# Expert rows transposed by DMA in 16-bit planes, with the first tile of a pass prepared one pass earlier

## What was changed

The normalised rows are stored in DRAM as two planes of 16-bit words: the 512 low halves of a row and then its 512 high halves. ScalarE makes the planes in the start-up with two copies for a block. A gathered tile is transposed by one DMA on the queue of SyncE, from one SBUF tile of 128 x 1024 16-bit words to another. ScalarE joins the two transposed planes into fp32 words with two copies, copies these into p_y, from which VectorE takes the low part as before, and rounds them into the high part; TensorE's four transposes of a tile are gone. The first tile of a pass is gathered, transposed and joined in the pass ahead (for pass 0 behind step 0). The gather of the third tile moves ahead in GpSimd's order, some weight loads wait for another signal, the stores of rows in the start-up are put in another order, and in step 0 ScalarE does the exponentials ahead of the rounding of the expert weights.

```diff
+JOIN_STEP = {2: 1, 5: 2}
...
-    xn_rows = nc.dram_tensor("xn_rows", (ROWS + P, DM), fp32, kind="Internal").ap()
+    xn_rows = nc.dram_tensor("xn_rows", (ROWS + P, 2 * DM), u16, kind="Internal").ap()
...
+        planes = [sb(f"planes{i}", [P, 2 * DM], u16) for i in range(2)]
+        xgT_planes = planes[0][:, :].rearrange("p (a c) -> p a c", c=P)
...
             def xn_store(t):
-                sp.wait_ge(ln_xn, t + 1)
-                sp.dma_start(xn_rows[t * P:(t + 1) * P, :], ring[:, t % 4, :]).then_inc(xn_kept[t % 4], 16)
+                sp.wait_ge(planes_made, 2 * t + 2)
+                sp.dma_start(xn_rows[t * P:(t + 1) * P, :], planes[t % 2][:, :]).then_inc(xn_kept[t % 4], 16)
...
-            def v_load(g, b):
+            def rows_transposed(c):
+
+                sp.dma_start(xgT_planes, xg[:, XG_BUF[c], :].bitcast(u16), transpose=True).then_inc(xt_in, 16)
+
...
                     sp.dma_start(dst[:, h, :, 1, :], rows[:, h, :, :]).then_inc(v_in[b], 16)
                     sp.dma_start(dst[W:P, h, :, 0, :], rows[0:W, h, :, :]).then_inc(v_in[b], 16)
+                    for c in arriving[:len(arriving) * h]:
+                        sp.wait_ge(xg_in[c], g * (16 * XG_BUF.count(c)) + 16)
                     sp.dma_start(dst[0:W, h, 1:TB, 0, :], rows[W:P, h, 0:TB - 1, :]).then_inc(v_in[b], 16)
+                if 0 in arriving:
+                    rows_transposed(0)
...
-            sp.dma_start(xn_rows[ROWS:ROWS + P, :], y[:, :]).then_inc(pad_kept, 16)
-            xn_store(0)
-            xn_store(1)
-            xn_store(2)
-            xn_store(3)
+            sp.dma_start(xn_rows[ROWS:ROWS + P, :], y[:, :].bitcast(u16)).then_inc(pad_kept, 16)
             pre_load("q1", w_split, pre_count("v0"))
             pre_load("k", w_split, pre_count("v2"))
             pre_load("q0", v_split, pre_count("v3"))
-            for n in range(4):
-                v_store(n)
-            xn_store(4)
-            xn_store(5)
+            v_store(0)
+            v_store(1)
+            xn_store(0)
+            v_store(2)
+            xn_store(1)
+            v_store(3)
             v_store(4)
             v_store(5)
+            xn_store(2)
+            xn_store(3)
+            v_store(6)
+            v_store(7)
+            xn_store(4)
+            v_store(8)
+            xn_store(5)
+            v_store(9)
             xn_store(6)
             xn_store(7)
-            for n in range(6, NV):
+            for n in range(10, NV):
                 v_store(n)
             sp.wait_ge(consts, 1)
             for b in range(NB):
                 for s in range(VS):
                     sp.wait_ge(v_kept[s], 32 * (NV // VS) * (b + 1) // NB)
-                v_load(0, b)
+                v_load(0, b, ((), (0, 1))[b])
             sp.wait_ge(routed, 1)
 
...
-                    sp.wait_ge(w_split, split_count(g, prev[-1], last) if prev else NF + g * NC)
+                    if name == "e1b":
+                        sp.wait_ge(x_joined, tile(g, 0) + 1)
+                    elif name == "q0":
+                        sp.wait_ge(x_joined, tile(g, 1) + 1)
+                    else:
+                        both = {"e1a": "e0b", "k": "o1"}.get(name)
+                        sp.wait_ge(w_split, split_count(g, both or prev[-1], last) if prev else NF + g * NC)
...
                         src = we[bass.ds(e, 1), :, half * 1024:(half + 1) * 1024].rearrange("o p n -> (o p) n")
                         sp.dma_start(stage[:, s, :], src).then_inc(w_in[s], 16)
+                        if name == "e1b":
+                            rows_transposed(1)
...
                                          ).then_inc(be_in, 16)
                     else:
                         sp.dma_start(slot_of(name), att[name](g + 1 if name in FIRST else g)).then_inc(w_in[s], 16)
+                        if name == "q0":
+                            rows_transposed(2)
...
-            def gather(g, c):
-
-                pool.wait_ge(y_added, 16 * (NZ - MP + 1) + g * (16 * MP) + 16 * c)
-                pool.wait_ge(x_mm, tile(g, 0) if c < 2 else tile(g, 1))
+            def gather(g, c, first=False):
+
+                if not first:
+                    pool.wait_ge(y_added, 16 * (NZ - MP + 1) + g * (16 * MP) + 16 * c)
+                    pool.wait_ge(x_joined, tile(g, 0) if c < 2 else tile(g, 1))
                 held()
                 nc.gpsimd.tensor_copy(idx[c][:, :], slot_token[:, bass.ds(g * MP + c, 1)]).then_inc(idx_done, 1)
                 pool.wait_ge(idx_done, tile(g, c) + 1)
                 held()
-                nc.gpsimd.indirect_dma_start(xg[:, XG_BUF[c], :], None, xn_rows,
+                nc.gpsimd.indirect_dma_start(xg[:, XG_BUF[c], :].bitcast(u16), None, xn_rows,
                                              bass.IndirectOffsetOnAxis(ap=idx[c][:, 0:1], axis=0)
                                              ).then_inc(xg_in[XG_BUF[c]], 16)
...
             def a_pass(g, last):
-                gather(g, 0)
                 gather(g, 1)
-                for name in ("e0a", "e0b", "o0", "o1"):
+                for name in ("e0a", "e0b"):
+                    lo(name, split_count(g, name, last))
+                if not last:
+                    gather(g, 2)
+                for name in ("o0", "o1"):
                     lo(name, split_count(g, name, last))
                 add(g, 0)
                 for name in ("e1a", "e1b"):
                     lo(name, split_count(g, name, last))
                 if not last:
-                    gather(g, 2)
-                if not last:
                     for name in FIRST:
                         lo(name, split_count(g, name))
                 add(g, 1)
                 if not last:
+                    gather(g + 1, 0)
                     for name in ("e2a", "e2b"):
                         lo(name, split_count(g, name, last))
                     add(g, 2)
 
+            gather(0, 0, True)
             with pool.Fori(0, G - 1) as g:
                 a_pass(g, False)
...
+            def planes_of(t):
+
+                act.wait_ge(ln_xn, t + 1)
+                if t >= 2:
+                    act.wait_ge(xn_kept[(t - 2) % 4], 16 * ((t - 2) // 4 + 1))
+                halves = ring[:, t % 4, :].bitcast(u16).rearrange("p (n h) -> p n h", h=2)
+                for h in range(2):
+                    nc.scalar.copy(planes[t % 2][:, h * DM:(h + 1) * DM], halves[:, :, h]).then_inc(planes_made, 1)
...
             v_hi_half(0)
             root(1)
             v_hi_half(1)
+            planes_of(0)
             v_hi_half(2)
             x_hi_half(2)
             x_hi_half(3)
+            planes_of(1)
             v_hi_half(3)
             root(2)
             v_hi_half(4)
             v_hi_half(5)
             hi("k", pre_arrived("k"))
+            planes_of(2)
             x_hi_half(4)
             x_hi_half(5)
+            planes_of(3)
             v_hi_half(6)
             v_hi_half(7)
             hi("q0", pre_arrived("q0"))
             x_hi_half(6)
             x_hi_half(7)
+            planes_of(4)
             hi("q1", pre_arrived("q1"))
             v_hi_half(8)
+            planes_of(5)
             v_hi_half(9)
...
-            def rows_hi(g, s, last):
-
-                if tile_at(X_STEP, s, last) is not None:
-                    act.wait_ge(x_mm, tile(g, X_STEP[s]) + 1)
-                    nc.scalar.copy(xgT[0][:, :, :].rearrange("p k c -> p (k c)"), p_y[:, :]).then_inc(x_hi, 1)
...
-                        for name in FIRST[1:]:
-                            hi(name, arrived(g, name))
-                    if s not in X_EARLY:
-                        rows_hi(g, s, last)
...
+            whole = planes[1][:, :].bitcast(fp32)
+
+            def rows_joined(g, c, last):
+
+                act.wait_ge(xt_in, g * (16 * MP) + 16 * (c + 1))
+                joined = planes[1][:, :].rearrange("p (a c h) -> p a c h", a=KC, h=2)
+                nc.scalar.copy(joined[:, :, :, 0], xgT_planes[:, 0:KC, :]).then_inc(x_low, 1)
+                act.wait_ge(x_low, g * MP + c + 1)
+                if c == 1 and not last:
+                    act.wait_ge(xg_in[XG_BUF[2]], g * 32 + 32)
+                nc.scalar.copy(joined[:, :, :, 1], xgT_planes[:, KC:2 * KC, :]).then_inc(x_joined, 1)
+
+            def rows_hi(g, c):
+
+                act.wait_ge(x_joined, tile(g, c) + 1)
+                nc.scalar.copy(p_y[:, :], whole)
+                nc.scalar.copy(xgT[0][:, :, :].rearrange("p k c -> p (k c)"), whole).then_inc(x_hi, 1)
...
+                                                 accum_out=rsum[:, s % 2, c:c + 1])
+                    e.then_inc(p_exp, 1)
+                if s == 0:
+                    act.wait_ge(y_mm, tile(g, 0))
+                    for name in ("e0a", "e0b"):
+                        hi(name, arrived(g, name, last))
+                for half, i in mine[ahead:]:
+                    item(g, half, i)
+                if s == 4 and not last:
+                    for name in FIRST[1:]:
```

(97 more changed lines are left out.)

## The program it belongs to

```python
def reference(L0_attn_x, L0_attn_wq, L0_attn_wk, L0_attn_wv, L0_attn_wo, L0_ffn_W_gate, L0_ffn_b_gate, L0_ffn_W_e, L0_ffn_b_e):
    ...
        D_MODEL = 512
        N_Q = 32
        N_KV = 8
        HD = 128
        SLIDE = 64
        ...
            s = jnp.einsum('bhgnd,bhmd->bhgnm', qg, k) * scale
            i = jnp.arange(N)[:, None]
            j = jnp.arange(N)[None, :]
            mask = j <= i
            if slide > 0:
                mask = mask & (i - j < slide)
            s = jnp.where(mask[None, None, None], s, jnp.asarray(-jnp.inf, s.dtype))
            p = jax.nn.softmax(s, axis=-1)
            o = jnp.einsum('bhgnm,bhmd->bhgnd', p, v)
        ...
    def _L0_ffn_ref(x, W_gate, b_gate, W_e, b_e):
        ...
        logits = x @ W_gate + b_gate
        _, top_idx = jax.lax.top_k(logits, TOP_K)
        y_all = jax.nn.relu(jnp.einsum('bsd,edh->bseh', x, W_e) + b_e)
        y = jnp.take_along_axis(y_all, top_idx[..., None], axis=2)
        return y.mean(axis=2)
    x = L0_attn_x
    xn = _layernorm(x, axis=-1)
    x = x + _L0_attn_ref(xn, L0_attn_wq, L0_attn_wk, L0_attn_wv, L0_attn_wo) + _L0_ffn_ref(xn, L0_ffn_W_gate, L0_ffn_b_gate, L0_ffn_W_e, L0_ffn_b_e)
    return x
```

## Where the time went without the edit

| what | before |
|---|---|
| median of 3 executions | 672.26 us (670.34 to 674.33) |
| the profiled execution | 673.71 us, span 672.0 us |
| TensorE matmul busy | 662.5 us, 99% |
| VectorE, ScalarE, GpSimd busy | 396.7, 342.3, 304.1 us |
| chain that ended last | TensorE 95%, DMA 2%, VectorE 2% |
| mean DMA traffic | 147 GB/s |
| expert weight load, 512 KB | 4.6 us from issue to landing (median) |
| mean granted TensorE clock | 0.997 |

### One profiled run, no edit

How to read it: one execution, slowest core, us unless ns; L and a number is a source line. 1 busy time by engine, 2 the same in 40 slices (tenths; PEclk the granted TensorE clock), 3 DMA queues, 4 the chain that set the end, 5 groups by cost and what they waited for, 6 DMA issues and landing times.

```text
span 672.0 us, 11365 instructions
## 1 busy us (share of the span) xinstructions
PE 662.5 (99%) x3584; PEld 568.2 (85%) x3584; DVE 396.7 (59%) x770; ACT 342.3 (51%) x894; POOL 304.1 (45%) x282
## 2 busy tenths in 40 slices
PE   7999999999999999999999999999999999999997
PEld 6788888888888888888888888888888888888886
DVE  5747267643765367643775367644675367644775
ACT  3241266634773367534763367535763376534643
POOL 4082155622582255622581256622581256522625
PEclk8999999999999999999999999999999999999999
DMA  8677855417370555427370546327370546327225
GB/s 291 226 268 264 222 196 155 123 31 224 107 213 11 120 188 174 103 35 231 112 202 6 128 180 183 94 43 236 105 201 0 149 159 187 90 47 233 62 71 196
DMA packets 64865, 98.56 MB, mean 147 GB/s; under 512 B 5840, under 2 KB 36560, under 8 KB 64848
## 3 DMA queue, kind: packets, MB, share of 16 engines
q1 hardware_dynamic: 59072, 83.92, 39.6%
q0 software_dynamic: 5776, 14.42, 10.4%
HBM read 77.09 MB, written 21.23 MB: 146 GB/s over the span
## 4 chain that ended last, share of the span: by engine, by line
PE 95%; DMA 2%; DVE 2%; ACT 0%; SPq 0%; issue 0%; DVEq 0%; ACTq 0%
PE p_item L1009 33%; PE p_out L1144 17%; PE p_y L1009 10%; PE p_out L1150 9%; PE p_o L1009 7%; PE p_scores L1190 5%; PE p_pt L1203 5%; PE p_item L1052 4%; PE p_scores L1192 3%; PE p_y L1216 1%; DMA v_rows<-qT_lo 1%; DMA stage<-in_wkv 1%; PE p_scores L1089 1%; PE p_y L1144 0%; DVE w_e_lo L740 0%; PE p_y L1100 0%
## 5 line engine op out<-in xcount | busy, mean ns | idle before, releaser
L430 POOL TENSOR_TENSOR w_e_lo<-stage,w_e_hi 128x1024 fp32r<-128x1024 f32 x47 | 120.3, 2761 | 103.6 <-ACT w_e_hi L562 103.6
L667 ACT ACTIVATE ring<-ring,nmax 128x96 f32<-128x96 f32 x256 | 92.9, 365 | 28.2 <-DVE nmax L952 27.9
L1009 PE MATMUL p_item<-xT_hi,w_q_hi 128*128 128x512 f32 x256 | 103.6, 405 | 0.0
L1144 PE MATMUL p_out<-w_o_hi,oT_hi 128*128 128x512 f32 x252 | 100.8, 400 | 0.0
L1009 PE MATMUL p_item<-xT_hi,w_q_lo 128*128 128x512 f32 x256 | 100.2, 391 | 0.0
L1009 PE MATMUL p_item<-xT_lo,w_q_hi 128*128 128x512 f32 x256 | 100.1, 391 | 0.0
L1144 PE MATMUL p_out<-w_o_lo,oT_hi 128*128 128x512 f32 x252 | 98.6, 391 | 0.0
L436 POOL TENSOR_TENSOR carry<-iota_e 128x1 f32<-128x1 f32 x69 | 21.2, 308 | 169.0 <-ACT y L683 158.7
L721 DVE TENSOR_TENSOR qT_lo<-p_item,qT_hi 128x512 fp32r<-128x512 f32 x64 | 43.9, 689 | 60.0 <-ACT qT_hi L572 60.0
L686 ACT CAST oT_hi<-p_o 128x512 fp32r<-128x512 f32 x64 | 37.4, 585 | 77.5 <-PE p_o L1009 77.5
L903 DVE TENSOR_TENSOR acc<-p_out,acc 128x512 f32<-128x512 f32 x63 | 43.4, 689 | 53.9 <-PE p_out L1150 53.9
(11 more groups left out here) (183 smaller groups left out, 1502.3 us busy)
## 6 DMA issues: line engine op xcount, KB each, us to landing
stage<-in_we SPq DMA_DIRECT2D x46, 512.0 KB, 4.6
stage<-in_wq SPq DMA_DIRECT2D x16, 512.0 KB, 4.7
v<-v_rows SPq DMA_DIRECT2D x32, 256.0 KB, 3.2
stage<-in_wo SPq DMA_DIRECT2D x16, 512.0 KB, 7.4
be_b<-in_be SPq DMA_DIRECT2D x23, 256.0 KB, 3.7
v_rows<-qT_hi SPq DMA_DIRECT2D x16, 256.0 KB, 2.7
v_rows<-qT_lo SPq DMA_DIRECT2D x16, 256.0 KB, 3.4
v<-v_rows SPq DMA_DIRECT2D x32, 128.0 KB, 3.2
```

The costliest lines, as they stand in the source:

```text
L430: nc.gpsimd.tensor_tensor(lo_ap, staged(name), F(hi_ap), ALU.subtract).then_inc(w_split, 1)
L667: e = nc.scalar.activation(pr[:, s % 2, c, :], pr[:, s % 2, c, :], ACT.Exp, bias=nmax[:, s % 2, c:c + 1], scale=1.0, accum_out=rsum[:, s % ...
L1009: ins = nc.tensor.matmul(out_ap, a, b, start=(n == 1), stop=(n == 3 * len(terms)))
L1144: nc.tensor.matmul(output_bank(u, last)[:, :], oT[0][:, h, :], w_o[n][:, h, :], start=(h + n == 0), stop=False)
```

## Expected

The prediction took TensorE's stream to bound the kernel. Its terms were 672.3 - 8.3 (transposes removed) + 3 (start) = 667 us, with 666.5 us as the likeliest end and a range of 660 to 676.

## On the chip

Change in run time: +0.94%.

The change made the kernel slower: the median went from 671.3 us (669.96 to 674.33, four executions: the three of the table ahead and one more) to 677.82 us (675.11 to 680.66, four executions), a ratio of 1.0094 with a 95% interval of 1.0061 to 1.0127.

The account below looks back on a forecast made before the run.

Parts of the forecast that it names:

- work taken off TensorE shortens a step: In the loop, TensorE busy 77.50 of 77.50 us a pass: less work there shortens a pass if the rest keeps feeding it.
- A set of transposes: Four 128x128 transposes of one expert tile on TensorE, from 258.87 to the next product at 259.23: 0.36 us.
- The sum, 8.3 us for 23 sets: Transposes of all 23 expert tiles taken off TensorE at 0.36 us each: 8.3 us saved in all.
- the condition that the rest keeps feeding TensorE: In a pass, the saving on TensorE holds as long as the other engines keep feeding it; no size given.
- ScalarE's slack in step 2: Between the cast of pT and its reader on TensorE: about 2.8 us of slack against 1.2 us added.
- The check that ScalarE would be in time for the cast of pT: Step 2: two joining copies add 1.2 us against 2.8 us of slack; holds unless the transposed rows come late.
- The joining copies: Two ScalarE copies in step 2 behind the exponentials, 0.58 us each as its casts take, 1.2 us added.
- The transposing DMA of the second tile: Transfer whose rows are joined in step 2: issued some 9 us before the join, its duration not known.
- The strongest way to the slower side: Transposing DMA over 12 us, ScalarE waits in step 2, TensorE loses some 2 us a pass, start 6 us: about 680 us.
- The start was put at 3 us: Paid once: sixteen plane copies on ScalarE and the first tile's gather, transposing and four copies before step 1: 3 us.

## Review

### Why the prediction was wrong

The prediction was 666.5 us, between 660 and 676, and so faster; the kernel took 677.8 us against 671.3, slower by 0.9%.

The main cause is a wait of TensorE that the change made out of two moves that each cost nothing there. In step 0 the exponentials went ahead of ScalarE's rounding of the expert weights, so that GpSimd, which subtracts behind that rounding, began its subtractions 5.8 us after the first scores of the pass (240.69 - 234.88 in pass 2) and not 2.7 us after them (238.36 - 235.66), 3.1 us later. And the gather of the third tile went between the expert weights' subtractions and the output weights'; it takes 1.76 us of GpSimd's order (245.43 to 247.19). Before, GpSimd waited 2.5 us at that place for ScalarE, and its subtractions ended 0.9 us before the output product began. So either move fits: 3.1 - 2.5 and 1.76 - 2.5 are both under 0.9. Both do not: 3.1 + 1.8 - 2.5 - 0.9 = 1.5 us. TensorE waited 1.18 us in step 2 of a pass, and that step grew from 7.57 to 9.01 us in passes 1 to 6, 8.6 us together. With the gather put back behind those subtractions alone the kernel took 667.9 us, and with the exponentials put back alone 668.6 us, both under the 671.4 us of before, with step 2 at 7.6 us in both.

The rows of the kernel before, pass 2: the first scores, GpSimd's two pairs of subtractions and the start of the output product.

```profile
235.66 0.25 PE L1190 MATMUL p_scores<-kT,qT_hi 128*128 128x192 f32 x1
238.36 4.76 POOL L430 TENSOR_TENSOR w_e_lo<-stage,w_e_hi 128x1024 fp32r<-128x1024 f32 x2 [12.16 <-ACT w_e_hi L562]
245.62 4.76 POOL L430 TENSOR_TENSOR w_o_lo<-stage,w_o_hi 128x1024 fp32r<-128x1024 f32 x2 [2.51 <-ACT w_o_hi L562]
251.24 0.48 PE L1144 MATMUL p_out<-w_o_hi,oT_hi 128*128 128x512 f32 x1
```

After the change, the same pass:

```profile
234.88 0.25 PE L1261 MATMUL p_scores<-kT,qT_hi 128*128 128x192 f32 x1
240.69 4.77 POOL L460 TENSOR_TENSOR w_e_lo<-stage,w_e_hi 128x1024 fp32r<-128x1024 f32 x2 [17.10 <-ACT w_e_hi L596]
247.19 4.73 POOL L460 TENSOR_TENSOR w_o_lo<-stage,w_o_hi 128x1024 fp32r<-128x1024 f32 x2
251.98 0.50 PE L1215 MATMUL p_out<-w_o_hi,oT_hi 128*128 128x512 f32 x1 [1.18 <-POOL w_o_lo L460]
```

Point by point:

- That work taken off TensorE shortens a step was right. A set of transposes was put at 0.36 us, from one start to the next, which was too small; steps 3 and 5 lost 0.49 us each (7.98 to 7.49). The price left out the first product behind a set, from whose start to the next it was 0.31 us (259.23 to 259.54) and is 0.23 without the set; that makes 0.44 of the 0.49. The sum, 8.3 us for 23 sets, was too large all the same: only 15 of the sets brought this, two in each of the first seven passes and one in the last, 7.4 us.
- The step that failed is the condition that the rest keeps feeding TensorE. The prediction checked ScalarE's slack in step 2, and put no price on GpSimd's order, although it was one of the things that the diff changed: that term was left at nothing and measured 1.44 us in each of six passes, 8.6 us. The rows to read were GpSimd's: the end of the low part of the output weights at 250.38 us, and its reader on TensorE at 251.24.
- The check that ScalarE would be in time for the cast of pT, the transposed exponentials, in step 2 held, with two of its terms off. The joining copies took 0.77 and 0.78 us, not 0.58. The transposing DMA of the second tile was put some 9 us ahead of the join; in pass 2 it was 6.6 us (247.26 to 253.85), and the transposed rows made ScalarE wait 8.5 us in seven passes, 1.8 us at most. Yet with the gather moved, step 2 takes its old 7.6 us with all of this in place. ScalarE's busy time rose by 45 us in all, although it loads its activation tables twice and no longer eight times (1.28 us each); what removed those loads was not tested.
- The strongest way to the slower side was taken to be a transposing DMA of over 12 us. It landed in 5.6 us as median and 8.3 at most, so the kernel became slower by another way than the one named.
- The first tile's transposes brought nothing in step 1 (5.20 to 5.36 before, 5.31 after, passes 1 to 6). The exponentials' move uses the gain up: with the exponentials alone put back behind the rounding, step 1 took 4.78 us in passes 2 to 6.
- The start was put at 3 us. In the profiles pass 0 began 4.4 us earlier. Part of that is a stretch at a lower clock in the profile before, 0.79 against 1.00 at 12 to 20 us, worth 0.21 x 8 = 1.7 us; another part goes with the new order of the stores, as ScalarE no longer waits 4.67 us for a store of the values, though no run changed that order alone. Pass 0 itself grew by 3.1 us, with step 1 at 9.27 us in place of 5.21. The profiled execution after the change is the fastest and hides part of this: passes 1 to the end cost 2.7 us net in the profiles (454.40 - 451.26 - 0.44), and the medians differ by 6.5. If the later passes took the same in all executions, the remaining 3.8 us lie ahead of pass 1; of those executions there is no trace, so this is not shown. With the gather alone put back, the same count leaves 2.5 us (the medians differ by 667.9 - 671.4 = -3.5 us, the profiles from pass 1 to the end by -6.0). By this count the term of 3 us was about right.

Pass 0 after the change, in stretches of 2 us with the busy time of each engine; the column behind the five engines is the granted clock:

```profile
88.00:90.00 2.00, 0.71 (x7) 0.47 (x5) 0.49 (x1) 2.00 (x3) 2.00 (x2) 1.00 0.91 364
90.00:92.00 2.00, 1.74 (x5) 1.42 (x6) 0.20 (x1) 1.94 (x4) 2.00 (x2) 0.66 0.53 215
92.00:94.00 2.00, 2.00 (x7) 1.51 (x6) 1.32 (x3) 2.00 (x5) 1.41 (x4) 0.50 0.09 18
```

TensorE, the first number behind the length, is busy 0.71 us of the first stretch. It waits 1.5 us for a low part of the queries; then its granted clock is 0.66 and 0.50 while it works. 0.50 is the lower of the two levels, 1.2 GHz; 0.66 is the mean of a stretch in which the level changed, as it is still 1.00 from 90.0 to 90.5 us. Matmuls start 0.43 us apart at the lower level instead of 0.23.

The Trainium skill, page "TensorE: Matmul & The Clock Gate", Part 1, says that the array's clock is halved or full and follows how busy TensorE has been. The trace agrees in pass 0, where the level fell behind the wait. The waits of 1.18 us in step 2 of passes 1 to 6 were not followed by a lower clock: it stayed at 1.00 (248 to 260 us in pass 2). The stretches at 0.66 and 0.50 cost (1 - 0.66) x 2 + (1 - 0.50) x 2 = 1.7 us on top of the wait.

Most executions of the kernel before have a mean clock of 1.000 or 0.999, and none of the four after has over 0.997 (0.997, 0.997, 0.995 and 0.992). An estimate from these: at 0.996, the middle of the four, (1 - 0.996) x 678 = 2.7 us are lost to the clock, and at 0.999 before 0.7 us, so about 2 of the 6.5 us between the medians are the clock.

With the first expert's weights loaded earlier, and the gather moved, the kernel took 666.9 us, but pass 0 still 79.85 us: TensorE then waited 2.44 us for the low part of pT, and ScalarE had made the four copies for the first tile just ahead of the rounding of pT. What share of pass 0 is owed to those copies was not measured alone.

### What to carry to other kernels

- When an engine is full, a change that relieves it must be checked against each engine that feeds it, in that engine's own order. The slack is what that engine waits on the way (2.5 us here) and the time from the end of its last feeding instruction to the start of the reader (0.9 us), and every move upstream draws on the same sum.
- Two moves that each fit into a wait may not fit together. A step that grew while its neighbours shrank, and didn't grow in the pass where one of the moves is absent (the last pass here, which has no third tile), is the place to look.
- Start-up work behind which TensorE falls idle can be paid twice: here once as a wait of 1.5 us and once as 1.7 us for the stretch at half clock behind it.

### What the runs showed of the hardware

- A DMA that transposes 128 x 1024 words of 16 bits from SBUF to SBUF takes 1.23 to 1.53 us on its issuing queue, where a plain transfer of 256 KB took about 0.33 to 0.6 us, and landed after 3.2 us at least, 5.6 as median and 8.3 at most, each behind loads issued ahead of it. A plain load of 256 KB, the bias, landed in 3.7 us as median. The Trainium skill, page "Advanced Engine Details and Errata", section "X-Bar Transpose (TRN2)", says that such DMAs are as fast as regular ones. The smallest landing time here, 3.2 us, agrees with that. The median of 5.6 us against 3.7 does not, nor does the time on the queue; the measurement decides here, with other loads under way.
- Such a DMA makes 1056 packets: the queue's packets rose from 59072 to 83360, 24288 for 23 tiles. The landing of the weights beside it hardly changed, 4.6 to 4.7 us.
- ScalarE's copy of 512 16-bit words in each partition took 0.77 us from one plane into every second word, and 0.63 us out of every second word into a plane. Its fp32 cast of 128x512 took 0.58 us. No run tells the share of the word size from that of the step between words.
